# Separate banks and buffers for half 0's experts, and every queue written out in a new order

**Trace summary.** How to read it: one execution, slowest core, us unless ns; L and a number is a source line. 1 busy time by engine, 2 the same in 40 slices (tenths; PEclk the granted TensorE clock), 3 DMA queues, 4 the chain that set the end, 5 groups by cost and what they waited for, 6 DMA issues and landing times.

```text
span 173.5 us, 5279 instructions
## 1 busy us (share of the span) xinstructions
PE 159.0 (92%) x2227; PEld 110.4 (64%) x2227; DVE 125.2 (72%) x354; ACT 79.5 (46%) x138; POOL 42.1 (24%) x62
## 2 busy tenths in 40 slices
PE   7988999999999997938987899999999989999993
PEld 5645758677777663724755667475776756757572
DVE  6589366987999879898296896759566686644453
ACT  2256675466646578705748641556122312221210
POOL 7834609920300007960041006100011000000000
PEclk9999999999999999995799999999999999999999
DMA  5988000000000000000000000000000000100001
GB/s 136 401 271 359 7 4 6 4 4 6 4 8 4 4 4 2 2 0 0 4 0 0 0 4 0 0 2 4 0 0 0 0 0 6 60 0 0 0 0 60
DMA packets 1895, 5.92 MB, mean 34 GB/s; under 512 B 208, under 2 KB 592, under 8 KB 1744
## 3 DMA queue, kind: packets, MB, share of 16 engines
q1 hardware_dynamic: 1152, 4.01, 6.5%
q10 hardware_dynamic: 720, 1.57, 2.5%
HBM read 5.06 MB, written 0.52 MB: 32 GB/s over the span
## 4 chain that ended last, share of the span: by engine, by line
PE 74%; DVE 14%; ACT 7%; issue 3%; DVEq 0%; ACTq 0%
PE banks L1476 10%; PE banks L1451 10%; PE banks L1454 10%; PE banks L1069 5%; PE banks L1262 5%; PE banks L1191 5%; PE banks L1160 3%; PE banks L1464 2%; PE banks L1241 2%; PE banks L1227 2%; PE banks L1198 1%; ACT f_hqT L576 1%; PE banks L1154 1%; ACT ffn_work L570 1%; PE banks L1366 1%
## 5 line engine op out<-in xcount | busy, mean ns | idle before, releaser
L1476 PEld LDWEIGHTS banks<-ews,rest 128*128 128x128 f32 x160 | 20.6, 191 | 7.8 <-issue 7.7
L1069 PE MATMUL banks<-idle 128*128 128x256 bf16 x143 | 21.1, 298 | 1.5 <-DVE idle L694 1.2
L671 ACT ACTIVATE full<-banks 128x512 f32<-128x512 f32 x20 | 11.9, 593 | 21.9 <-PE banks L1451 21.9
L1476 PE MATMUL banks<-ews,rest 128*128 128x128 f32 x160 | 21.0, 275 | 0.0
L1451 PE MATMUL banks<-nT,ews 128*128 128x512 f32 x40 | 20.6, 597 | 0.0
L1027 DVE TENSOR_TENSOR xnT<-full,banks 128x512 f32<-128x512 f32 x20 | 13.7, 683 | 9.6 <-PE banks L1454 7.3
L1454 PE MATMUL banks<-nT,ews 128*128 128x512 f32 x40 | 20.4, 592 | 0.0
L1069 PEld LDWEIGHTS banks<-idle 128*128 128x128 bf16 x143 | 15.0, 107 | 5.6 <-DVE idle L694 1.2
L1039 DVE TENSOR_TENSOR rest<-xnT,banks 128x512 f32<-128x512 f32 x20 | 13.7, 687 | 5.2 <-PE banks L1464 4.6
L494 ACT ACTIVATE pT<-banks 128x768 f32<-128x768 f32 x16 | 12.9, 809 | 6.0 <-PE banks L1241 6.0
L296 POOL TENSOR_SCALAR ve<-mv 128x4 f32<-128x4 f32 x8 | 2.1, 257 | 56.2 <-DVE mv L701 56.2
(11 more groups left out here) (183 smaller groups left out, 326.4 us busy)
## 6 DMA issues: line engine op xcount, KB each, us to landing
ews<-in_ew SPq DMA_DIRECT2D x1, 1928.5 KB, 8.5
fws<-in_fw SPq DMA_DIRECT2D x1, 768.0 KB, 8.3
cT<-in_ctxT ACTq DMA_DIRECT2D x2, 256.0 KB, 5.8
x_all<-in_x SPq DMA_DIRECT2D x2, 256.0 KB, 5.0
lws<-in_lw ACTq DMA_DIRECT2D x1, 449.0 KB, 8.8
sels<-in_sel ACTq DMA_DIRECT2D x1, 320.0 KB, 9.0
a<-in_aw ACTq DMA_DIRECT2D x1, 256.0 KB, 5.3
out_x<-x_all SPq DMA_DIRECT2D x1, 256.0 KB, 2.0
```

The source lines that it names most:

```text
L671: nc.scalar.activation(e_sil[:, k % 2, :], bank[k % 2][:, :], ACT.Silu).then_inc(sm["e_silr"], 1)
L1069: mm(bank[t][:, 0:2 * S], idle[:, 0:128], idle[:, :], start=True, stop=True)
L1476: last = mm(bank[t][:, b * D:(b + 1) * D], e_h[:, u, b * S:(b + 1) * S], expert(c)[2], start=(c == 0 and (b == 0 or s == 1 and b == 2)), s ...
```

**Timings so far.**

| what | value |
|---|---|
| median of 3 runs | 173.44 us |
| the profiled execution's span | 173.5 us |
| TensorE (PE) busy | 159.0 us, 92% |
| VectorE (DVE) busy | 125.2 us, 72% |
| ScalarE (ACT) busy | 79.5 us, 46% |
| GpSimd (POOL) busy | 42.1 us, 24% |
| chain that ended last | PE 74%, DVE 14%, ACT 7%, issue 3% |

**Computes.**

```
x = x + tanh(g_xattn[0]) * xattn0(layernorm(x), ctx)   # 16 heads of 8, causal
x = x + tanh(g_ffn[0])   * ffn0(layernorm(x))          # ternary weights, 8-bit activations, inner 512
x = x + tanh(g_xattn[1]) * xattn1(layernorm(x), ctx)   # 16 heads, each sees 8 of the 128 keys
x = x + tanh(g_ffn[1])   * moe(layernorm(x))           # 16 experts of 64 (top 2) and a shared part of 256
```

**Change tried.** The experts' three working buffers move from `full`, `xnT` and `rest1` into `vz`, which nothing reads after layer 0's attention. The banks of layer 1's attention, router and experts are given by tables and functions. The gate and up projections of a chunk become two calls, and so do the two VectorE steps of a chunk, so that they can be ordered apart. The loops of all queues are replaced by one call after another in a new order; the explicit table loads of ScalarE (the three writes to `table`) are gone. The dummy matmuls are placed anew; of the 101 behind the attention 89 are left.

```diff
-        e_sil = full[:, 0:2, :]
-        e_t = xnT
-        e_h = rest1[:, 0:2, :]
+        vzf = vz[:, :, :, :].rearrange("p b v c -> p (b v c)")
+        e_sil, e_t, e_h = (vzf[:, 2 * W * k:2 * W * (k + 1)].rearrange("p (u n) -> p u n", u=2) for k in range(3))
...
-            return bank[6 if n >= HALF else 6 + n % 2]
+            return bank[7 if n >= HALF else 6 + n % 2]
...
+        def spread_bank(m):
+            return bank[5 if m >= NC - 1 and m % 2 else 3]
+        def hidden_bank(i):
+            return (0, 1, 2)[i % 3] if i < 2 * NC else (0, 1, 2, 4)[i % 4]
+        def gate_bank(n):
+            return bank[4 if n >= HALF else 1 + n % 2]
+        def up_bank(n):
+            return bank[5 if n >= HALF else 3 + n % 2]
+        def hT_bank(n):
+            return bank[7 if n >= HALF else 5]
+        T3, S3, P3, Y3, T4, LG, WT = ((1, 4), (6, 7), (1, 4), (2, 5), (0, 4), (3, 5), (3, 7))
```

```diff
             def gate_up(n):
-                u = n % 2
-                if n >= 2:
+                if n == HALF:
+                    pe.wait_ge(sm["f_hTs"], n)
+                if n >= HALF:
+                    pe.wait_ge(sm["f_silr"], n)
+                    pe.wait_ge(sm["f_hr"], n)
+                elif n >= 2:
                     pe.wait_ge(sm["f_silr"], n - 1)
                     pe.wait_ge(sm["f_hr"], n - 1)
...
             def h_transposes(n):
                 u = n % 2
                 pe.wait_ge(sm["f_htr"], n + 1)
-                if n >= 1:
+                if n >= HALF:
+                    pe.wait_ge(sm["f_res"], n)
+                elif n >= 1:
                     pe.wait_ge(sm["f_hTs"], n)
...
-            def hidden_proj(k):
+            def gate_proj(k):
+                s = k // NC
+                pe.wait_ge(sm["t4s"], s + 1)
+                if k == NC + 1:
+                    pe.wait_ge(sm["lgs"], 2)
+                hidden_free(2 * k)
+                mm(bank[hidden_bank(2 * k)][:, :], expert(k % NC)[0], nT4[:, s, :],
+                   start=True, stop=True).then_inc(sm["e_gp"], 1)
+            def up_proj(k):
+                hidden_free(2 * k + 1)
+                mm(bank[hidden_bank(2 * k + 1)][:, :], expert(k % NC)[1], nT4[:, k // NC, :],
+                   start=True, stop=True).then_inc(sm["e_up"], 1)
```

More of the change, by code:

```diff
@@ L364, in _ @@
             bias_into_x0(1)
[L365 to L368, removed]
+            queries_masked(0)
+            queries_masked(1)
+            queries_masked(2)
+            queries_masked(3)
+            pool.wait_ge(sm['x_bo'], 2)
+            pool.wait_ge(sm['qm_ok'], 2 * HG)
             spread_values(1, HALF, B, 4)
-            nc.gpsimd.memset(wT[:, :], 0.0).then_inc(sm["wT_zero"], 1)
@@ L371, in _ @@
             rstd_of(1, 0)
             own_tokens(0, 0)
+            own_tokens(0, 1)
             own_tokens(1, 0)
             rstd_of(1, 1)
[L375 to L381, removed]
-            own_tokens(1, 1)
@@ L383, in _ @@
[L383 to L395, removed]
+            late_normalize()
@@ new lines, in _ @@
+            exp(0, 0)
+            max_copy(0, 1)
+            k_copy(1)
+            weights_abs(0)
+            exp(0, 1)
+            max_copy(1, 0)
+            weights_abs(1)
+            xT_copy(1)
+            half1_masked(0)
+            exp(1, 0)
+            weights_abs(2)
+            q_copy(1)
+            max_copy(1, 1)
+            half1_masked(1)
+            exp(1, 1)
+            half1_masked(2)
+            half1_masked(3)
+            v_copy(1)
+            max_copy(2, 0)
+            max_copy(2, 1)
@@ new lines, in _ @@
+            weights_scaled(0)
+            exp(2, 0)
+            exp(2, 1)
+            weights_scaled(1)
+            max_copy(3, 0)
+            max_copy(3, 1)
+            weights_out(0)
+            exp(3, 0)
+            exp(3, 1)
+            max_copy(4, 0)
+            weights_scaled(2)
+            weights_out(1)
+            weights_out(2)
+            exp(4, 0)
+            max_copy(4, 1)
+            exp(4, 1)
+            max_copy(5, 0)
+            exp(5, 0)
+            max_copy(5, 1)
@@ new lines, in _ @@
+            split_max(0, 0)
+            normalize_half(1)
+            top(0, 1)
+            split_max(0, 1)
+            top(1, 0)
+            split_max(1, 0)
+            heads_out(0)
+            top(1, 1)
+            split_max(1, 1)
+            top(2, 0)
+            split_max(2, 0)
+            top(2, 1)
+            split_max(2, 1)
+            weight_scales()
+            dve.wait_ge(sm['x_bo'], 1)
+            residual(0)
+            top(3, 0)
+            split_max(3, 0)
+            weights_clipped(0)
@@ new lines, in _ @@
+            top(3, 1)
+            split_max(3, 1)
+            heads_out(1)
+            weights_clipped(1)
+            top(4, 0)
+            residual(1)
+            split_max(4, 0)
+            heads_out(2)
+            top(4, 1)
+            weights_clipped(2)
+            split_max(4, 1)
+            dve.wait_ge(sm['a_y'], 3)
+            heads_out(3)
+            top(5, 0)
+            split_max(5, 0)
+            residual(2)
+            residual(3)
+            layer_stats(0, 0 // HALF)
@@ new lines, in _ @@
+            layer_stats(1, 1 // HALF)
+            top(5, 1)
+            split_max(5, 1)
+            layer_stats(2, 2 // HALF)
+            layer_stats(3, 3 // HALF)
+            aggregate(1, 0)
+            top(6, 0)
+            heads_out(4)
+            split_max(6, 0)
+            top(6, 1)
+            dve.wait_ge(sm['x_bo'], 2)
+            residual(4)
+            split_max(6, 1)
+            x_normalize(0)
+            top(7, 0)
+            heads_out(5)
+            split_max(7, 0)
+            top(7, 1)
@@ new lines, in _ @@
+            split_max(7, 1)
+            x_quantize(0)
+            residual(5)
+            layer_stats(4, 4 // HALF)
+            layer_stats(5, 5 // HALF)
+            heads_out(6)
+            dve.wait_ge(sm['a_on'], 7)
+            dve.wait_ge(sm['a_y'], 7)
+            heads_out(B - 1)
+            residual(B - 2)
+            dve.wait_ge(sm['w_deq'], 1)
+            dve.wait_ge(sm['ld_l'], 16)
+            ffn(0, False)
+            residual(B - 1)
+            layer_stats(B - 2, 1)
+            layer_stats(B - 1, 1)
@@ new lines, in _ @@
+            ffn(1, False)
+            aggregate(1, 1)
+            ffn(2, True)
+            ffn(3, True)
+            ffn_residual(2)
+            dve.wait_ge(sm['f_hstep'], STEPS2 * HALF)
+            x_quantize(1)
+            ffn_residual(3)
+            ffn_stats(2)
+            ffn_stats(3)
+            aggregate(2, 0)
+            layer1_normalize(2, n3, 0, 'n3r')
+            ffn(4, False)
+            softmax3_args(0)
+            ffn(5, False)
+            softmax3_normalize(0)
+            ffn(6, False)
@@ new lines, in _ @@
+            gate_times_up(5)
+            weighted(5)
+            residual3(1)
+            gate_times_up(6)
+            weighted(6)
+            gate_times_up(7)
+            layer1_normalize(3, n4, 1, 'n4r')
+            weighted(7)
+            gate_times_up(8)
+            gate_times_up(9)
+            weighted(8)
+            weighted(9)
+            router_pick(1)
+            router_weights(1)
+            gate_times_up(10)
+            weighted(10)
+            gate_times_up(11)
+            weighted(11)
@@ new lines, in _ @@
+            dve.wait_ge(sm['e_yp'], NC)
+            moe_residual(0, 6, 0, W)
+            gate_times_up(12)
+            gate_times_up(13)
+            weighted(12)
+            weighted(13)
+            gate_times_up(14)
+            weighted(14)
+            gate_times_up(15)
+            weighted(15)
+            gate_times_up(16)
+            gate_times_up(17)
+            weighted(16)
+            weighted(17)
+            gate_times_up(18)
+            gate_times_up(19)
+            weighted(18)
@@ L1264, in heads, with xq_transposes @@
                 last.then_inc(sm["a_PV"], 1)
+            def xq_transposes(s):
+                pe.wait_ge(sm["f_xqr"], s + 1)
+                if s:
+                    pe.wait_ge(sm["proj_out"], J_VO[1] + 1)
+                for b in range(s * HALF, (s + 1) * HALF):
+                    c = b - s * HALF
+                    last = nc.tensor.transpose(bank[(4, 0)[s]][:, :].bitcast(BF16)[:, c * S:(c + 1) * S],
+                                               f_xq[:, b * D:(b + 1) * D], identb[:, :])
+                last.then_inc(sm["f_xqTp"], 1)
@@ new lines, in h_transposes @@
+            def h_transposes(n):
+                u = n % 2
+                pe.wait_ge(sm["f_htr"], n + 1)
+                if n >= HALF:
+                    pe.wait_ge(sm["f_res"], n)
+                elif n >= 1:
+                    pe.wait_ge(sm["f_hTs"], n)
+                for c in range(4):
+                    last = nc.tensor.transpose(hT_bank(n)[:, c * S:(c + 1) * S],
+                                               f_ht[:, u, c * 128:(c + 1) * 128], ident)
```

(217 more changed lines are left out.)

793 lines of the change are left out of this document (361 added, 432 removed).

**Predicted.** The prediction took TensorE's expert tail to set the end, its start being what could move. Terms: 173.4 - 3.7 + 1.3 - 1.0 + 0.9 - 1.5 = 169.4 us; it predicted 169.2 us, range 165.0 to 173.0.

**Outcome.** New time over old: 0.9625, so faster.

The kernel after takes 167.23 us (median of 4 runs, 167.12 to 167.39), the kernel before 173.52 us (median of 4, 172.6 to 173.7). The ratio is 0.9625, 95% interval 0.9586 to 0.9663: 6.3 us faster.

A forecast was written before the change was run, and what follows sets the result against it.

The forecast's parts named there:

- the start of the experts: Half 0's expert transposes start near 102.8 instead of 106.5 us, 3.7 us less.
- The end is set by TensorE, and what the change can move is where the expert tail starts: From 106.9 us the chain is nearly all expert matmuls on TensorE, 66.6 us to the end of the span.
- TensorE's own work is not the limit: Between 66 and 107 us the chain alternates between VectorE and ScalarE; TensorE fills waits with 101 dummy matmuls of 273 ns.
- Half 0's last residual near 81.5 us: The residual ending half 0's feed-forward part, behind ffn(4) at 86.3 us before, was expected near 81.5 us.
- From there to the expert transposes 21.3 us: VectorE's order: statistics to 85.5, ffn(4) to ffn(6) with softmax to 97, last normalization to 102.7, transposes near 102.8 us.
- A table reload on the chain, +1.3 us: ScalarE's table reloads, no longer written ahead, take 1.28 us each; one on the chain gives 1.3 us back.
- The clock, -1.0 us: TensorE's clock was 0.75 from 80 to 90 us; a better filled queue may win back 1 us.
- The tail, +0.9 and -1.5 us: The expert tail gains h_transposes(7) and down(7), about 0.9 us, and loses about 1.5 us of idle time.
- The attention, 0: Attention is TensorE bound before and after the change, so it was counted as 0.
- The way in which it would have got slower: TensorE waits behind VectorE's layer work in half 0's ten expert steps, 0.7 us each: 176 us; slower had chance 0.10.

**Why the time came out below the forecast, and which of its terms held.**

The forecast was 169.2 us with a range of 165.0 to 173.0; measured were 167.23 us. The main cause of the gain is the order in the middle of the kernel: half 0's expert work starts 9.3 us earlier in the traces (97.21 against 106.47 us), because VectorE, TensorE and ScalarE finish half 0's feed-forward part and its layer-1 attention ahead of half 1's feed-forward sequences. With that order alone, in the old banks, and ScalarE's Silu table loaded ahead as in the kernel before, the kernel took 170.27 us, where the old order with its clock kept up by 18 more dummy matmuls took 172.60 us: 2.3 us, the largest single part. On top of that come the clock itself (1.8 us), sequence 7 behind the start of the experts, which the banks apart allow (1.5 us), and the attention's order (1.2 us at full clock). These four come from runs on two chips and add up to 6.8 us against 6.3 measured, so each is good to some tenths. What TensorE does from there on hardly changed: 67.0 us before, 68.2 us after.

That the time fell near the forecast owes something to luck. By its terms the start of the experts (with the clock and the reload) moves by 3.4 us and the work behind it shrinks by 0.6; in the two traces the start moved by 9.3 us and the rest grew by 1.2. The misses pull in both directions, and the profile before was of a longer execution than the median. Point by point:

- **The end is set by TensorE, and what the change can move is where the expert tail starts.** Held. From 110 to 160 us TensorE is busy 9.9 to 10.0 of every 10 us in the kernel after, and in all eight traces the end comes 67.0 to 68.2 us behind the start of half 0's expert transposes.
- **Ahead of that, TensorE's own work is not the limit.** This was misread in one place. In the kernel before the chain of waits lies on TensorE from 78.9 to 85.7 us, at a granted clock of 0.50 for most of it, with real matmuls and no dummies.
- **Half 0's last residual near 81.5 us.** It came at 77.87. This was the step most mis-sized. The forecast named `ffn(4)` as what held the residual back. In the trace of before `ffn(4)` was done at 82.35 us, and 3.40 us more were VectorE's wait for a down projection that stood behind half 1's transposes in TensorE's queue. In the kernel after that wait is gone: `ffn(3)` runs from 71.27 to 73.1 us, ahead of half 1's quantization and not behind it. Besides, `ffn(0)` starts 1.5 us sooner (64.15 against 65.65 us).
- **From there to the expert transposes 21.3 us.** Measured 19.3 us (77.87 to 97.21). The steps ran in the order foretold; the three `ffn` with the softmax between them took 10.1 us where 11.5 were forecast. Put together, the start of the experts moved by 9.3 us where 3.7 were forecast, with the clock's part inside the 9.3.
- **A table reload on the chain, +1.3 us.** It missed. The two reloads around exp end at 86.49 and 89.01 us, while VectorE is busy with `ffn(5)` until 87.5 and with the softmax until 89.8; the one ahead of the first silu ends at 63.31 us and `ffn(0)` starts at 64.15, straight behind VectorE's attention work. There it is a tie: the first silu and the residual ahead of `ffn(0)` both end at 64.02 us, so this reload is on the profile's chain, but by these times taking it away alone would not start `ffn(0)` sooner; no run did that to this kernel. And it is free only in this order. With the attention in its old order the kernel took 169.68 us, and 168.4 us at full clock with the table loaded by hand ahead of time; with the new order in the old banks, the same line took it from 172.16 to 170.27 us. The Trainium skill, page "ScalarE: Activation LUTs", section "What ACT_TABLE_LOAD costs", gives about 1283 ns for the load and about 1380 ns for a drain beside it. The trace agrees on the load (1.28 us) and shows no drain here: the silu ahead ends at 85.19 us, the exp starts at 86.50 us. The measurement decides.
- **The clock, -1.0 us.** The direction held, the size was about half. With 18 more dummy matmuls ahead of half 1's transposes the old kernel stayed at 1.00 and took 172.60 us against 174.4 us on the same chip: 1.8 us. The forecast took the 0.75 of a 10 us stretch and missed that VectorE waited behind it. (In its one run at full clock the kernel before took 172.64 us, so 5.4 us of the gain are there without any loss of clock.) The kernel after was not given more dummies for this (131 records against 143 in all); it has real half 0 work in the place where TensorE used to idle.
- **The tail, +0.9 and -1.5 us.** The +0.9 held: sequence 7's transposes and down projection now stand in it (0.44 and 0.33 us). The -1.5 did not come: the old tail had only about 0.7 us of a real wait in it, for the router weights, and TensorE's idle time in the last stretch went from 3.58 to 3.40 us; and `scores3_bias(1)`, 0.86 us, moved in too. The last stretch grew by 1.2 us.
- **The attention, 0.** It missed: its order is worth 1.2 us at full clock (168.4 us with the old order, the mean of two runs, against 167.23). Both orders have TensorE 95% busy in it (60.92 of 64.32 us, 58.61 of 61.79 us), so a busy share near full didn't say that nothing was to be had.
- **The way in which it would have got slower**, TensorE waiting behind VectorE because of a single spread bank and three hidden banks, did not come about: TensorE shows 9.95 us of work from 100 to 110 us and 4.95 to 5.00 us in every 5 us from 110 to 130 us.
- **What the banks apart bring** was not priced in the forecast. With sequence 7's feed-forward put back ahead of the experts, and the banks left apart, the kernel took 168.75 us, so moving it behind their start is worth 1.5 us. That this needs the banks apart is read from the kernel before and not run: there the expert transposes write bank 5, the bank of sequence 7's transposes, and wait for its last copy.

**What to carry to other kernels.**

When two halves of a batch run through a chain of stages and one engine sets the end, look for the last thing that the first half needs before that engine can start its long stage, and for what of the second half stands ahead of it in any queue, not only in the busiest one: here a down projection stood behind the other half's transposes. Here the banks shared by the two halves mattered in one place, where they forced such an order (1.5 us). A table load of 1.28 us cost nothing in one order and about 1.2 us in another, according to what else was waited for at that moment, so read it against the engine that consumes the result.

**What the runs showed of the hardware.**

A wait of 2.24 us on TensorE, with gaps of 0.33, 0.38 and 0.69 us near it, was followed by a granted clock of 0.50 (1.2 GHz) for some 7 us; in the kernel after, the longest idle time in that stretch is 1.05 us, and the clock stays at 1.00. The same kernel before, run again, had mean clocks from 0.979 to 1.000 and spans from 173.4 to 170.9 us, so the dip is there in one run and not in the next. The new order is not free of it: with the attention in its old order and the table loaded ahead, two of four runs had a mean clock of 0.99 and took 1.5 to 2.1 us more than the mean of the other two.

Tiny VectorE instructions became long while GpSimd was at work. In the kernel after, a TENSOR_SCALAR on 128x4 elements took 0.17 us when GpSimd was idle and 1.57 us when it was not. VectorE and then GpSimd in the kernel after:

```profile
57.75 0.17 DVE L847 TENSOR_SCALAR f_a<-f_a 128x4 f32<-128x4 f32 x1
...
74.87 1.57 DVE L847 TENSOR_SCALAR f_a<-f_a 128x4 f32<-128x4 f32 x1
```

```profile
74.01 1.52 POOL L346 TENSOR_TENSOR vb<-full,lws 128x512 f32<-128x512 f32 x1
75.47 0.95 POOL L416 MEMSET wT<- 128x1024 bf16 x1
```

The long one ends at 76.44 us, and GpSimd's memset at 76.42. It sits in the quantization of half 1, ahead of half 0's last residual, so about 1.4 us of the chain are lost there; in the kernel before two such instructions took 0.74 and 1.33 us, about 1.7 us lost, and ended at 75.10 and 76.56 us, where GpSimd's two multiplications ended at 75.07 and 76.53. The memset is new in this place: the kernel before writes `wT` at 34.28 us, and so does the kernel with the new order in the old banks, at 34.62 us. In that kernel the same TENSOR_SCALAR takes 0.69 us and ends at 76.72 us, with GpSimd's multiplication ahead of it at 76.69. By this comparison about 0.9 us of the 1.4 come with the memset that the change moved. The Trainium skill, page "SBUF — State Buffer", section "🔬 SBUF: two separate sides", describes the ports that VectorE and GpSimd share as an exclusive lock, held for a whole instruction, and the trace agrees: in each of these pairs the end of the one is the end of the other within 0.03 us. Moving GpSimd's work away from there, the memset above all, was not tried.
